# A multi-layer network on one core: operand tiles summed and split two at a time

## The edit

The operand's tiles are taken in pairs of neighbouring k. One VectorE instruction forms the sum of a pair (128x1024), one ScalarE instruction its upper part, one VectorE instruction its lower part. In place of four places for tiles (`TILES = 4`) and two for sums (`SUMS = 2`) there are two places for pairs (`PAIRS = 2`) and one for a pair's sum: the same memory. Sum, upper and lower part of pair p+1 are issued at the first step of pair p; ScalarE waits until TensorE has left pair p-1. TensorE waits once per pair. At the start, all four feature tiles of the first rows are made before the first pair.

```diff
-TILES = 4
-SUMS = 2
+PAIR = 2
+PAIRS = 2
...
-        joined = sb("joined", [P, SUMS, N])
-        t_hi, t_lo = sb("t_hi", [P, TILES, N], F32R), sb("t_lo", [P, TILES, N], F32R)
+        joined = sb("joined", [P, PAIR * N])
+        t_hi, t_lo = sb("t_hi", [P, PAIRS, PAIR * N], F32R), sb("t_lo", [P, PAIRS, PAIR * N], F32R)
...
         def operand(la, part):
             half, r, k = part
             if la is L1:
-                return features[r][:, half * la.kt + k, :]
-            return target(layers[la.index - 1], half, r, k)
+                pair = features[r][:, half * la.kt + k:half * la.kt + k + PAIR, :]
+            else:
+                pair = (even if layers[la.index - 1] is L2 else odd)[:, half, r, k:k + PAIR, :]
+            return pair.rearrange("p a n -> p (a n)")
...
+            def split_pair(p):
+                n = order_of_pairs[p]
                 b, la, i, k = order_of_tiles[n]
-                if n in sum_no:
-                    act.wait_ge(tile_joined, sum_no[n] + 1)
-                    source = joined[:, sum_no[n] % SUMS, :]
+                if p in sum_no:
+                    act.wait_ge(tile_joined, sum_no[p] + 1)
+                    source = joined[:]
...
-                if n >= TILES:
-                    act.wait_ge(pe_done, used(n - TILES))
-                nc.scalar.activation(t_hi[:, n % TILES, :], source, ACT.Copy).then_inc(tile_hi_done, 1)
+                if p >= PAIRS:
+                    act.wait_ge(pe_done, used(order_of_pairs[p - PAIRS] + PAIR - 1))
+                nc.scalar.activation(t_hi[:, p % PAIRS, :], source, ACT.Copy).then_inc(tile_hi_done, 1)
...
                 finish_beside(b, la, m, k)
-                for t in sums_at(n):
-                    split_tile(t)
+                if k % PAIR == 0 and n // PAIR + 1 < len(order_of_pairs):
+                    split_pair(n // PAIR + 1)
                 if k % la.steps == 0 and slab_of(n) + AHEAD in split_no:
                     split_slab(slab_of(n) + AHEAD)
...
+            def join_pair(p):
...
-                if sum_no[n] >= SUMS:
-                    dve.wait_ge(tile_ready, tile_of_sum[sum_no[n] - SUMS] + 1)
+                if sum_no[p] > 0:
+                    dve.wait_ge(tile_ready, pair_of_sum[sum_no[p] - 1] + 1)
+                nc.vector.tensor_tensor(joined[:], operand(la, both[0]), operand(la, both[1]),
                                         PRODUCTS[m][3]).then_inc(tile_joined, 1)
...
-            multiply_feature(0, 0, 0)
-            multiply_feature(0, 0, 1)
-            add_feature(0, 0, 0)
-            add_feature(0, 0, 1)
-            join_tile(0)
+            for j in range(k_in):
+                multiply_feature(0, 0, j)
+            for j in range(k_in):
+                add_feature(0, 0, j)
+            join_pair(0)
             split_slab(0)
-            split_tile(0)
-            multiply_feature(0, 0, 2)
-            multiply_feature(0, 0, 3)
-            add_feature(0, 0, 2)
-            add_feature(0, 0, 3)
-            join_tile(1)
-            split_tile(1)
+            split_pair(0)
             for n, (b, la, i, k) in enumerate(order_of_tiles):
                 m = la.order[i]
-                for t in sums_at(n):
-                    if t in sum_no:
-                        join_tile(t)
+                p = n // PAIR + 1
+                if k % PAIR == 0 and p in sum_no:
+                    join_pair(p)
                 g = slab_of(n) + AHEAD
                 if k % la.steps == 0 and g - 1 in split_no:
                     split_slab(g - 1)
-                if n + 2 < len(order_of_tiles):
-                    split_tile(n + 2)
+                if k % PAIR == 0 and p < len(order_of_pairs):
+                    split_pair(p)
                 if k % la.steps == 0 and g in join_no and join_no[g][0] == "dve":
                     join_slab(dve, nc.vector, g)
                 beside(b, la, m, k)
                 if k == la.kt - 1:
                     finish(b, la, m)
...
-                pe.wait_ge(tile_ready, n + 1)
+                if k % PAIR == 0:
+                    pe.wait_ge(tile_ready, n // PAIR + 1)
```

More of the change, by code:

```diff
@@ L143, in build @@
     slab_of_raw = {q: (g, j) for g, qs in raw_no.items() for j, q in enumerate(qs)}
-    sum_no, tile_of_sum = {}, []
-    for n, (b, la, i, k) in enumerate(order_of_tiles):
+    order_of_pairs = [t for t in range(len(order_of_tiles)) if order_of_tiles[t][3] % PAIR == 0]
+    sum_no, pair_of_sum = {}, []
+    for p, n in enumerate(order_of_pairs):
+        b, la, i, k = order_of_tiles[n]
         if len(parts(la, la.order[i], k)) == 2:
[L147 to L153, removed]
+            sum_no[p] = len(pair_of_sum)
+            pair_of_sum.append(p)
     kept = nc.dram_tensor("kept", (len(first_save), P, SLAB), F32, kind="Internal").ap()
@@ L233, in wait_operand @@
             if la is L1:
-                eng.wait_ge(feat_ready, (b * 2 + r) * k_in + FEATURE_ORDER[r].index(half * la.kt + k) + 1)
+                made = max(FEATURE_ORDER[r].index(half * la.kt + k + j) for j in range(PAIR))
+                eng.wait_ge(feat_ready, (b * 2 + r) * k_in + made + 1)
             else:
-                eng.wait_ge(ready[half][r], joins(b, layers[la.index - 1], k))
+                eng.wait_ge(ready[half][r], joins(b, layers[la.index - 1], k + PAIR - 1))
         def bias_column(la, half, f):
@@ L310, in _ @@
                 if la is L3 and (i, s) == (0, 2) and b + 1 < blocks:
-                    sp.wait_ge(tile_joined, sum_no[tile_at(b, L2, 6, L2.kt - 1)] + 1)
+                    sp.wait_ge(tile_joined, sum_no[tile_at(b, L2, 6, L2.kt - 1) // PAIR] + 1)
                     load_x(b + 1, 0)
@@ L336, in split_slab @@
                                      ACT.Copy).then_inc(w_hi_done, 1)
-            def split_tile(n):
+            def split_pair(p):
+                n = order_of_pairs[p]
                 b, la, i, k = order_of_tiles[n]
-                if n in sum_no:
-                    act.wait_ge(tile_joined, sum_no[n] + 1)
-                    source = joined[:, sum_no[n] % SUMS, :]
+                if p in sum_no:
+                    act.wait_ge(tile_joined, sum_no[p] + 1)
+                    source = joined[:]
                 else:
@@ L406, in _ @@
             split_slab(1)
-            split_tile(0)
+            split_pair(0)
             act.wait_ge(cols_loaded, 16)
-            split_tile(1)
-            split_tile(2)
             for n, (b, la, i, k) in enumerate(order_of_tiles):
@@ L431, in split_slab @@
                                         w[:, g % SLABS, 0, :].bitcast(F32), ALU.subtract).then_inc(w_split, 1)
-            def join_tile(n):
-                b, la, i, k = order_of_tiles[n]
+            def join_pair(p):
+                b, la, i, k = order_of_tiles[order_of_pairs[p]]
                 m = la.order[i]
@@ L438, in join_tile, with split_pair @@
                     wait_operand(dve, b, la, part)
-                if sum_no[n] >= SUMS:
-                    dve.wait_ge(tile_ready, tile_of_sum[sum_no[n] - SUMS] + 1)
-                nc.vector.tensor_tensor(joined[:, sum_no[n] % SUMS, :], operand(la, both[0]), operand(la, both[1]),
+                if sum_no[p] > 0:
+                    dve.wait_ge(tile_ready, pair_of_sum[sum_no[p] - 1] + 1)
+                nc.vector.tensor_tensor(joined[:], operand(la, both[0]), operand(la, both[1]),
                                         PRODUCTS[m][3]).then_inc(tile_joined, 1)
[L444 to L447, removed]
+            def split_pair(p):
+                b, la, i, k = order_of_tiles[order_of_pairs[p]]
+                if p in sum_no:
+                    source = joined[:]
                 else:
@@ L450, in split_tile @@
                     source = operand(la, part)
-                dve.wait_ge(tile_hi_done, n + 1)
-                nc.vector.tensor_tensor(t_lo[:, n % TILES, :], source,
-                                        t_hi[:, n % TILES, :].bitcast(F32), ALU.subtract).then_inc(tile_ready, 1)
+                dve.wait_ge(tile_hi_done, p + 1)
+                nc.vector.tensor_tensor(t_lo[:, p % PAIRS, :], source,
+                                        t_hi[:, p % PAIRS, :].bitcast(F32), ALU.subtract).then_inc(tile_ready, 1)
             def finish(b, la, m):
@@ L529, in add_feature @@
                 if b > 0:
-                    dve.wait_ge(tile_joined, sum_no[tile_at(b - 1, L3, L3.order.index("M6"), L3.kt - 1)] + 1)
+                    dve.wait_ge(tile_joined, sum_no[tile_at(b - 1, L3, L3.order.index("M6"), L3.kt - 1) // PAIR] + 1)
                 dve.wait_ge(x_product, n + 1)
@@ L621, in _ @@
                 split_cross(0, r)
-            multiply_feature(0, 0, 0)
-            multiply_feature(0, 0, 1)
-            add_feature(0, 0, 0)
-            add_feature(0, 0, 1)
-            join_tile(0)
-            split_slab(0)
-            split_tile(0)
-            multiply_feature(0, 0, 2)
-            multiply_feature(0, 0, 3)
-            add_feature(0, 0, 2)
```

(16 more changed lines are left out.)

## The program it belongs to

```python
xw = x @ cross_w                       # x: 4096 x 512, float32
h = x * xw[:, None] + cross_b + x
h = relu(h @ W1.T + b1)                # 512 -> 2048
h = relu(h @ W2.T + b2)                # 2048 -> 2048
h = relu(h @ W3.T + b3)                # 2048 -> 1024
h = relu(h @ W4.T + b4)                # 1024 -> 512
return h @ Wo.T + bo                   # 512 -> 1
```

## Baseline

| | |
|---|---|
| Time, median of 3 | 2385.96 us |
| Profiled execution, its own time | 2384.24 us |
| Its span | 2382.4 us, mean granted clock 0.997 |
| TensorE busy | 2328.9 us (98%), 10208 matmuls |
| VectorE busy | 1675.8 us (70%), 2136 instructions |
| ScalarE busy | 1032.2 us (43%), 1433 instructions |
| GpSimd busy | 145.7 us (6%) |
| DMA | 320.59 MB, mean 135 GB/s |
| 50 to 100 us: TensorE, VectorE busy | 47.69, 49.52 us |
| 300 to 400 us: TensorE, VectorE busy | 85.63, 64.98 us |
| 400 to 600 us: TensorE, VectorE busy | 192.75, 184.18 us |
| 1300 to 1600 us: TensorE, VectorE busy | 300.00 us (1326 matmuls), 160.72 us |

### Profiler output for the unedited kernel

The page is one execution under the profiler, slowest core; times in us unless marked ns, Lnnn a source line. Parts: engine busy times, 40 slices in busy tenths (PEclk is TensorE's granted clock), DMA queues, the critical chain, the costliest instruction groups (busy, mean ns, idle before and its releaser), DMA issues.

```text
span 2382.4 us, 27231 instructions
## 1 busy us (share of the span) xinstructions
PE 2328.9 (98%) x10208; PEld 1918.0 (81%) x10208; DVE 1675.8 (70%) x2136; ACT 1032.2 (43%) x1433; POOL 145.7 (6%) x47
## 2 busy tenths in 40 slices
PE   6999998998999999999999999999999999999999
PEld 4888876887888888888788888888888888888887
DVE  8946766899694666689869356566977745665685
ACT  4443323544554332354455433245455442335444
POOL 2200000333010000012200000000000000000000
PEclk9999999999999999999999999999999999999999
DMA  5556567455433543663423223232332323223320
GB/s 203 186 187 211 157 218 268 167 192 199 133 133 106 184 144 105 204 235 106 154 89 98 97 89 106 97 127 95 98 104 92 99 93 101 98 98 98 98 91 25
DMA packets 86693, 320.59 MB, mean 135 GB/s; under 512 B 9754, under 2 KB 9754, under 8 KB 85538
## 3 DMA queue, kind: packets, MB, share of 16 engines
q1 hardware_dynamic: 86562, 318.85, 40.6%
HBM read 282.10 MB, written 36.72 MB: 134 GB/s over the span
## 4 chain that ended last, share of the span: by engine, by line
PE 84%; DVE 9%; DMA 4%; issue 2%; POOLq 1%; SPq 0%; ACT 0%; DVEq 0%; ACTq 0%
PE bank L716 28%; PE bank L718 28%; PE bank L717 28%; DMA kept<-stage 3%; DVE t_lo L452 2%; DVE w L430 2%; DVE joined L441 2%; DVE odd L477 1%; DVE odd L489 1%; POOLq L157 1%; DMA stage<-w_slabs 0%; DVE odd L523 0%; SPq L286 0%; DVE odd L468 0%; DMA odd<-x 0%
## 5 line engine op out<-in xcount | busy, mean ns | idle before, releaser
L716 PE MATMUL bank<-t_hi,w 128*128 128x512 f32 x3392 | 1324.6, 391 | 35.4 <-DVE t_lo L452 15.7
L717 PE MATMUL bank<-t_lo,w 128*128 128x512 f32 x3392 | 1321.7, 390 | 0.0
L718 PE MATMUL bank<-t_hi,w 128*128 128x512 f32 x3392 | 1321.5, 390 | 0.0
L430 DVE TENSOR_TENSOR w<-stage,w 128x1024 fp32r<-128x1024 f32 x424 | 525.8, 1240 | 443.3 <-ACT w L335 443.3
L716 PEld LDWEIGHTS bank<-t_hi,w 128*128 128x128 f32 x3392 | 637.9, 188 | 178.3 <-DVE w L430 28.8
L718 PEld LDWEIGHTS bank<-t_hi,w 128*128 128x128 f32 x3392 | 637.9, 188 | 133.0
L717 PEld LDWEIGHTS bank<-t_lo,w 128*128 128x128 f32 x3392 | 638.1, 188 | 132.1
L349 ACT ACTIVATE t_hi<-joined 128x512 fp32r<-128x512 f32 x360 | 227.1, 632 | 827.6 <-PE bank L718 543.0
L335 ACT ACTIVATE w<-stage 128x1024 fp32r<-128x1024 f32 x424 | 443.8, 1047 | 119.8 <-DVE stage L258 86.3
L452 DVE TENSOR_TENSOR t_lo<-joined,t_hi 128x512 fp32r<-128x512 f32 x360 | 263.6, 733 | 12.3 <-ACT t_hi L349 12.2
L258 POOL TENSOR_TENSOR stage<-stage 128x1024 f32<-128x1024 f32 x42 | 145.3, 3463 | 998.0 <-DMA stage<-w_slabs 998.0
(11 more groups left out here) (43 smaller groups left out, 673.6 us busy)
## 6 DMA issues: line engine op xcount, KB each, us to landing
stage<-w_slabs SPq DMA_DIRECT2D x340, 512.0 KB, 3.8
stage<-kept SPq DMA_DIRECT2D x182, 512.0 KB, 3.2
kept<-stage SPq DMA_DIRECT2D x70, 512.0 KB, 6.1
odd<-x SPq DMA_DIRECT2D x8, 1024.0 KB, 7.5
out<-odd SPq DMA_DIRECT2D x8, 2.0 KB
cols<-columns SPq DMA_DIRECT2D x1, 28.0 KB, 1.7
bias_out<-out_bias SPq DMA_DIRECT2D x1, 0.0 KB
```

Of the source, the lines that this page charges most:

```text
L430: nc.vector.tensor_tensor(w[:, g % SLABS, 1, :], stage[:, raw_no[g][0] % RAWS, :], w[:, g % SLABS, 0, :].bitcast(F32), ALU.subtract).then_ ...
L716: nc.tensor.matmul(to, wh, hi, start=k == 0 and not on, stop=False, skip_group_check=on)
L717: nc.tensor.matmul(to, wh, lo, start=False, stop=False, skip_group_check=on)
L718: done = nc.tensor.matmul(to, wl, hi, start=False, stop=end, skip_group_check=on)
```

## Forecast, written ahead of the run

TensorE was taken to set the pace, busy 2328.9 of 2382.4 us. To the kernel before came 3.7 us at the start, minus 1 to 2 returned, plus a few short waits: 2388.8 us, range 2384.5 to 2396.

## Timing with the edit

The kernel needs nearly the same time, 0.49% more.

The changed kernel took 2397.07 us (median of 4 runs, 2395.78 to 2401.55) against 2385.91 us; the ratio is 1.0049, with a 95% interval from 1.0037 to 1.0062. So the change costs about 11 us. The two traces are thus 17.3 us apart where the medians are 11.2 us apart: what the traces show adds up to more than the typical loss.

A forecast was written before the change was run, and what follows sets the result against it.

The forecast's parts named there:

- 3.7 us later at the start: Start: two more feature products and sums, 1.28 and 1.41 us, plus about 0.5 us each for wider sum and lower part.
- 1 to 2 us may come back while VectorE is nearly full: At 50 to 100 us and 400 to 600 us, fewer, longer operations could return 1 to 2 us of TensorE's idle time.
- The saving per pair: VectorE over 284 pairs: some 65 us saved on lower parts, some 35 us on sums, nearly all off the path.
- The loop of kept slabs, which the change doesn't shorten: Stores and loads from 300 to 400 us: TensorE's 14.4 us idle belong to them, and the change doesn't shorten them.
- the lead that the change takes away: Third layer: a pair begins only when TensorE starts the one before; about 4.3 us of 5.4, fits by 1 us.
- The strongest rival: Layers three and four: work beside tiles eats 1 us slack at most of 36 product starts, 0.25 us each; 2399 us.
- slower by over 0.2%: Whole kernel: the outcome of a time more than 0.2% above the kernel before, given a chance of 0.35.

## Review

### Why the prediction was wrong

**The main cause.** With pairs in two places the joins of weight slabs on VectorE came one step of TensorE later, and the loop of transfers that hangs on them lost its lead. VectorE takes a join only after a part whose place TensorE must first have left. With four places for single tiles that was the place freed three steps before the slab's use, with two places for pairs it is the one freed two steps before. In product M2 of the first block's second layer the joins started 12.3 to 12.7 us before their use, and now 7.5 to 10.3 us (8.4 us for half of them; the others, between two pairs, mostly come a little earlier). A slab is stored after its join, a later slab is loaded after that store, and this loop takes some 7 us per slab where TensorE takes 5.4, so it can't make up what it lost. At the end of M2 VectorE's join waited for a slab that landed 0.8 us after TensorE had nothing left to do, with the finish of M2's eight banks behind it in the queue; TensorE stood 3.9 us for that finish and lost some 2.7 us more at the lower clock (granted 0.50). With nothing changed but VectorE's slab joins put ahead of the pairs' lower parts the kernel took 2391.65 us in place of 2397.07, and TensorE waited 0.7 us there. With the joins left late and only the banks' finish put ahead of them, TensorE didn't wait there at all (2387.91 us; part of that gain is at another wait, which the kernel before has as well).

**The second cause is the start.** With the first pair's work alone done in two halves, in the order of the kernel before, the changed kernel took 2393.71 us. With that and the earlier joins it took 2387.41 us, 1.0007 (0.9998 to 1.0015) of the kernel before. So the two places, start and join order, hold 9.7 of the 11.2 us; the remaining 1.6 us is within the uncertainty.

**"3.7 us later at the start": right.** The prediction summed two more products and two more sums of features, and half a microsecond each for the wider sum and lower part. The first matmul came 3.70 us later, and with the first pair in halves the kernel was 3.4 us faster, or 4.2 us faster where the joins had been moved as well (2391.65 to 2387.41 us). Not foreseen was that TensorE's matmuls would then follow each other every 0.43 us until 33.4 us in place of 27.5, which made the delay 4.75 us.

**"1 to 2 us may come back while VectorE is nearly full": not kept, and not for the reason given.** The prediction counted on fewer, longer operations. The delay did fall, from 4.75 to 3.28 us by the first layer's product M3, but it was 5.7 us by the start of the second layer. The kernel before with only its start put in the late order, all tiles single, shows the same fall and rise (3.2, 1.7, 4.1 us), so neither comes from the pairs alone. From 400 to 600 us TensorE idled 8.5 us against 7.3. The saving per pair was oversized too. The prediction took the mean of 0.73 us for a lower part; where GpSimd doesn't hold VectorE up one tile takes 0.68 us, and such operations follow each other every 0.60 us, where pairs follow every 1.13 us. Two tiles in one are 0.07 us shorter, not 0.2. VectorE lost 44 us of busy time and not 100.

**"The loop of kept slabs, which the change doesn't shorten": the step that failed.** It was said of the 14.4 us of idle time in one stretch, and the loop was then left out of the sum, as if transfers were untouched by what VectorE does. The loop's turn hardly changed; its lead did. The prediction named the lead that the change takes away, a pair can only be begun when TensorE starts the pair before it, and asked only whether the pair itself is in time. It did not ask what else stands behind it in the same queue. This term was sized at zero and is 5.4 us (2397.07 to 2391.65 us) to 6.3 us (2393.71 to 2387.41 us, with the first pair in halves). Without it the sum of 2385.9 + 3.7 = 2389.6 would have stood 2.1 us below what the kernel then took, 2391.65 us; with it the time left the range of 2384.5 to 2396 us.

**The strongest rival, 2399 us from third and fourth layer products that miss their 1 us of slack: it didn't happen.** From 1200 to 2380 us, two blocks and more with all four layers, TensorE was busy 1178.65 us of 1180 in the changed kernel and 1176.95 us before. The slack itself was estimated well: in the third block's third layer the second pair's lower part was done at 1621.29 us and TensorE needed it at 1622.36, 1.1 us later. That the rival's 2399 us lies within 2 us of the measured time is luck, and a forecast of slower by over 0.2% would have been right for a reason that had not been named.

**What stays open.** The pairs shift smaller waits too. In the traces of all five kernels with pairs TensorE loses 2.7 to 3.3 us ahead of the second block's product M6 in the first layer (it waits 2.2 us for VectorE at M7, where before it waited for nothing), wins 2.1 us back in that block's third layer, and loses 0.5 us in each later block; the kernel with single tiles and the late start shows none of this. In the first block the second layer's M7 and the third layer lose and win back up to 3 us at a time. GpSimd's joins fall beside other VectorE operations than before; no run isolates that as the cause. The kernel with both places put right ends 3.4 us behind the one before in the two traces, and 1.6 us in the medians.

### What to carry to other kernels

When work is made wider and places fewer, look at what stands behind it in the same engine's queue, and not only at whether the widened work itself is in time: a wait for TensorE in VectorE's queue that ends one step later delays every transfer that VectorE releases behind it, here from 12.7 to 8.4 us ahead of use. A loop of transfers that takes longer per turn than the computation (some 7 us against 5.4) lives on its lead: the 4.3 us lost at product M2's first join were still missing at its last store. In this kernel, operations that wait for a transfer belong behind the finish of the banks that the next product needs: that order alone, at the last step of the second layer's products, with all the rest of the change in place, took 2387.91 us against 2397.07, and it also shortened a wait from 7.0 to 2.1 us that the kernel had before the change.

### What the runs showed of the hardware

At its own pace and without a wait, a float32 operation of VectorE on two operands of 128x512 from SBUF starts 0.60 us after the one before, and one on 128x1024 takes 1.13 to 1.14 us of the queue: doubling the width saves 0.07 us. (The durations that the profile gives, 0.68 and 1.22 us, overlap the next operation.) The kernel before:

```profile
1132.41 1.21 DVE L430 TENSOR_TENSOR w<-stage,w 128x1024 fp32r<-128x1024 f32 x1
1133.54 0.67 DVE L452 TENSOR_TENSOR t_lo<-joined,t_hi 128x512 fp32r<-128x512 f32 x1
1134.14 0.67 DVE L523 TENSOR_TENSOR odd<-odd 128x512 f32<-128x512 f32 x1
```

The Trainium skill, "VectorE: DVE Perf Modes", section "The TRN2 errata — SBUF-src ops pay a fixed extra latency per instruction", says that a fixed cost is paid once per instruction, and gives 58 cycles beside one cycle per element at 0.96 GHz. That is an estimate of 0.59 and 1.13 us, and for the pace from one operation to the next the trace agrees.

VectorE and GpSimd slow each other when both work on two operands from SBUF. In the kernel before, the first two feature products of VectorE took 5.59 us beside a pair of GpSimd's slab joins, and the next two, alone, 1.28 us; the joins took 2.6 and 2.8 us, near the 2.4 us of one that is alone. It also goes the other way: from 1131.81 us on, beside fifteen operations of VectorE that follow each other at their usual pace (three of them are above), one join of GpSimd lasts 12.42 us.

```profile
13.95 5.30 POOL L258 TENSOR_TENSOR stage<-stage 128x1024 f32<-128x1024 f32 x2 [13.02 <-DMA stage<-w_slabs]
14.21 5.59 DVE L523 TENSOR_TENSOR odd<-odd 128x512 f32<-128x512 f32 x2
1131.81 12.42 POOL L258 TENSOR_TENSOR stage<-stage 128x1024 f32<-128x1024 f32 x1 [4.13 <-DMA stage<-w_slabs]
```

The Trainium skill, "GPSIMD Engine Reference", section "Specifications", names this: the two share their SBUF interfaces, with contention where VectorE has two SBUF inputs.

Three places for single tiles in place of four, in the kernel before, cost 100 us (2485.87 us), though the busy time of ScalarE and VectorE fell a little (ScalarE 1032.2 to 1015.7 us, VectorE 1675.8 to 1656.9 us): one upper part ahead of the banks' finish in ScalarE's queue is enough. That VectorE and ScalarE take their instructions strictly in order, while TensorE may pull weight loads forward, is what the Trainium skill says in "TensorE: Matmul & The Clock Gate", section "Architectural detail: the array is 16× 32×32, not 1× 128×128", on engine queue depths. For VectorE and ScalarE the traces here agree: with pairs VectorE's finish of M2's banks starts at 199.83 us, right behind a join that waited 3.55 us. No run here tests it for TensorE.
